# One attention stage alone, or beside the other eight stages of its neighbours' images

## The diff under test

Two images and more are now under way at once. While attention of image n runs, the same five engine programs also hold the later stages (convolution to filter) of image n-1 and the first stages (statistics, coordinates, table) of image n+1. HBM scratch (indices, weights, tables, padded attention output) has two slots that alternate. The loop has four trips of two images; before it the first stages of image 0 run alone, after it the later stages of image 7.

Each stage's engine programs have become generators that yield the place, in their own items, of what they issue next. `Pace` turns that place into a time in units of attention groups, by a start and a rate of each stage, and the attention program of each engine calls `upto` four times a group: what is due up to then is issued there. So every engine has one fixed order in which stage work stands in the quarters between attention's own blocks. A stage's start less the start before is the number of groups beside which it stands. Stages follow one another; each waits (`begin`) for what the one before left.

```diff
+class Pace:
+    def __init__(self, eng, plan, engine, pos):
+        self.running = []
+        for stage, t0, rate, after in plan:
+            program = stage.get(engine)
+            if program:
+                it = program(eng, pos[stage["pos"]], after)
+                self.running.append([t0 + next(it) * rate, it, t0, rate])
+    def upto(self, now):
+        while self.running:
+            first = min(self.running, key=lambda r: r[0])
+            if first[0] > now:
+                return
+            x = next(first[1], NEVER)
+            if x == NEVER:
+                self.running.remove(first)
+            else:
+                first[0] = first[2] + x * first[3]
...
+RATES = {"st": .5, "cv": .68, "co": 1.25, "dc": .85, "tb": 1.1, "pl": .48, "sp": .4, "sf": 1.0, "fi": .65}
+STARTS = {"st": .8, "cv": 10.2, "co": 22.5, "dc": 34.2, "tb": 51.0, "pl": 70.5, "sp": 102.6, "sf": 110.2, "fi": 114.5}
...
-        img = ctx.enter_context(nc.Fori(0, B))
+        run_alone(nc, plan("st", "co", "tb"), {"head": {"image": 0, "slot": 0}})
+        with nc.Fori(0, PAIRS) as m:
+            for p in range(2):
...
+                run_together(nc, at, here, plan("st", "cv", "co", "dc", "tb", "pl", "sp", "sf", "fi"), pos)
+                clear(nc, sems)
+        run_alone(nc, plan("cv", "dc", "pl", "sp", "sf", "fi"), {"tail": {"image": B - 1, "slot": 1}})
```

The gathers are POOL's only DMAs now; all other loads and stores are issued by SP:

```diff
+    def gpsimd(self, pool, pos, pace):
+        for n in range(NGROUP):
+            pace.upto(n - 1)
+            pool.wait_ge(self.idx_loaded[n % IS], (n // IS + 1) * 16)
+            if n > 1:
+                pool.wait_ge(self.samples_used, n - 1)
+            for i in range(GATHERS):
+                pool.indirect_dma_start(self.G[n % 2][:, i, :, :].rearrange("p a c -> p (a c)"), None, entries[i % HEADS],
...
+    def vector(self, dve, pos, pace):
+        for n in range(NGROUP + 2):
+            w, u, v = n, n - 1, n - 2
+            if 0 <= u < NGROUP:      # bias, maxima of group u
...
+            pace.upto(n)
+            if w < NGROUP:           # multiply and add the samples of group w
...
+            pace.upto(n + .25)
+            if v >= 0:               # divide, group v
...
+            pace.upto(n + .5)
+            if v >= 0:
+                dve.wait_ge(self.y_ready, v + 1)
+                dve.scalar_tensor_tensor(part, self.y_ps.rearrange("p (i w) -> p i w", i=WS), c["pb"][:, 0:1], part, ALU.add, ALU.add).then_inc(self.y_used, 1)
...
+            pace.upto(n + .75)
```

More of the change, by code:

```diff
@@ L269, in tensor @@
[L269 to L277 removed]
+    raw_ready = m.sem("raw_ready")
@@ new lines, in zero_attention, with _ @@
+def zero_attention(nc, at, tidy):
+    with nc.Block() as block:
+        @block.vector
+        def _(dve):
+            for i in range(VS):
+                dve.memset(at.vals[i][:, :, :, :], 0.0)
+            dve.memset(at.Qm[:, :, :, :], 0.0).then_inc(tidy, 1)
+            dve.wait_ge(tidy, 1)
+            for i in range(VS):
+                for p2 in range(2):
+                    last = dve.memset(at.vals[i][p2 * Q:(p2 + 1) * Q, p2, :, HD:NV], 1.0)
+            last.then_inc(tidy, 1)
+            dve.wait_ge(tidy, 2)
```

2632 lines of the change are left out of this document (1317 added, 1315 removed).

## The program it belongs to

```python
x = x + _L0_conv_ref(_gn(x), ...)   # window attention, keys and values sampled at moved places
x = x + _L1_conv_ref(_gn(x), ...)   # x rounded to 0..255, 3x3 convolution with rounded weights
x = x + _L2_conv_ref(_gn(x), ...)   # 8x8 cosine transform, divided, rounded, clipped to -128..127
x = x + _L3_conv_ref(_gn(x), ...)   # strip pooling, 1x1 convolution, strip filters of 11 and 7 taps
```

## Where the time went without the edit

| what | us |
|---|---|
| median of three executions | 37832.95 |
| lowest, highest | 37764.13, 37851.18 |
| the profiled execution | 37777.4 |
| its span, first to last instruction | 37775.6 |
| POOL's gathers, busy (line 580) | 16634.9 |
| DVE busy | 18878.7 |
| PE busy | 20362.3 |

### One profiled run, no edit

How to read it: one execution, slowest core, us unless ns; L and a number is a source line. 1 busy time by engine, 2 the same in 40 slices (tenths; PEclk the granted TensorE clock), 3 DMA queues, 4 the chain that set the end, 5 groups by cost and what they waited for, 6 DMA issues and landing times. The chain is left out here.

```text
span 37775.6 us, 369378 instructions
## 1 busy us (share of the span) xinstructions
PE 20362.3 (54%) x107136; PEld 16420.8 (43%) x107136; DVE 18878.7 (50%) x31384; ACT 12882.1 (34%) x31912; POOL 18257.1 (48%) x18756
## 2 busy tenths in 40 slices
PE   4445744457444574445744457444574445844457
PEld 3333733337333364333633336333463333733337
DVE  5445454454544545445554455544555445554454
ACT  1333313333133331333413334133341333413334
POOL 3774137741377413774137741377413774137741
PEclk7667776677666777667866678766787667866678
DMA  4223342233422335223342233422334223342233
GB/s 139 65 64 106 125 144 65 64 106 125 143 65 63 106 117 152 65 63 106 126 145 65 63 106 125 146 65 63 107 129 143 64 64 106 128 142 64 65 105 129
DMA packets 1870391, 3810.70 MB, mean 101 GB/s; under 512 B 552353, under 2 KB 1090977, under 8 KB 1734177
## 3 DMA queue, kind: packets, MB, share of 16 engines
q0 software_dynamic: 708608, 1880.24, 18.1%
q1 hardware_dynamic: 1140256, 1785.90, 16.3%
q10 hardware_dynamic: 20480, 134.23, 1.4%
HBM read 2413.57 MB, written 1385.17 MB: 101 GB/s over the span
## 5 line engine op out<-in xcount | busy, mean ns | idle before, releaser
L580 POOL DMA_INDIRECT at_G<-table,at_idxg x16384 | 16634.9, 1015 | 5106.8 <-issue 5005.1
L736 DVE TENSOR_TENSOR at_M<-at_G,at_wtsc 128x2048 f32<-128x2048 f32 x1024 | 2348.3, 2293 | 5498.6 <-DMA at_G<-table,at_idxg 5497.1
L594 ACT ACTIVATE at_KM<-at_bank,at_headmask 128x256 f32<-128x256 f32 x4096 | 1612.5, 475 | 9460.6 <-PE at_bank L636 7883.2
L636 PE MATMUL at_bank<-at_ident,at_keys 128*128 128x128 f32 x2048 | 676.0, 434 | 7139.2 <-DVE at_keys L745 7139.2
L609 ACT ACTIVATE at_E<-at_S,at_mx 128x64 f32<-128x64 f32 x16384 | 4019.2, 333 | 1443.4 <-DVE at_mx L718 1422.4
L710 DVE TENSOR_TENSOR at_S<-at_bank,at_bias 128x512 f32<-128x512 f32 x2048 | 1319.4, 686 | 5498.5 <-PE at_bank L650 5498.5
L636 PEld LDWEIGHTS at_bank<-at_ident,at_keys 128*128 128x128 f32 x2048 | 296.1, 204 | 7522.9 <-issue 7522.9
L650 PE MATMUL at_bank<-at_KM,at_Qm 128*128 128x256 f32 x8192 | 3277.4, 569 | 483.4 <-ACT at_KM L594 483.1
L650 PEld LDWEIGHTS at_bank<-at_KM,at_Qm 128*128 128x128 f32 x8192 | 2316.2, 298 | 1229.7 <-ACT at_KM L594 772.4
L667 PE MATMUL at_bank<-at_vals,at_PT 128*128 128x68 f32 x16384 | 2080.6, 280 | 1030.2 <-DVE at_S L710 1021.3
L667 PEld LDWEIGHTS at_bank<-at_vals,at_PT 128*128 128x128 f32 x16384 | 1964.5, 196 | 1440.1 <-issue 1428.0
(11 more groups left out here) (233 smaller groups left out, 39955.7 us busy)
## 6 DMA issues: line engine op xcount, KB each, us to landing
table<-tb_T SPq DMA_DIRECT2D x2048, 256.0 KB, 3.0
at_G<-table,at_idxg POOLq DMA_INDIRECT x16384, 2.6
cv_xr<-x_padded SPq DMA_DIRECT2D x256, 640.0 KB, 9.4
st_x<-in_x SPq DMA_DIRECT2D x256, 512.0 KB, 11.7
tb_x<-in_x POOLq DMA_DIRECT2D x256, 512.0 KB, 7.4
at_x<-in_x SPq DMA_DIRECT2D x256, 512.0 KB
x_padded<-at_x ACTq DMA_DIRECT2D x256, 512.0 KB, 5.1
x<-cv_x POOLq DMA_DIRECT2D x256, 512.0 KB, 7.6
```

The lines of the kernel that those rows point to most:

```text
L580: pool.indirect_dma_start(G[j % 2][:, i, :, :].rearrange("p a c -> p (a c)"), None, entries[i % HEADS], bass.IndirectOffsetOnAxis(ap=idxg[ ...
L594: last = act.activation(KM[:, :, h, :], kt_ps.rearrange("p (w k) -> p w k", w=GP), ACT.Copy, scale=headmask[:, h:h + 1])
L636: mm = pe.transpose(kt_ps[:, p * P:(p + 1) * P], keys[u.j % 2][:, p, :], ident[:, :])
L736: dve.tensor_tensor(M[:, :, :, :].rearrange("p n a c -> p (n a) c"), G[w.j % 2][:, :, :, :].rearrange("p n a c -> p (n a) c"), weights.rea ...
```

## On the chip

Change in run time: -19.1%.

The changed kernel takes 30,573 us (median of 4 runs, 30,564 to 30,594) against 37,832 before: a ratio of 0.8085, with a 95% interval of 0.8071 to 0.8099. The forecast was 29,160, so 1413 us are missing. The profiled execution took 30,594, with a span of 30,592.

What follows compares the result with a forecast made beforehand. POOL was taken as the floor, DVE and PE within 15%, with waits between in-order programs added: 3377 us a round, 27,016 for eight, plus 2144 running alone, 29,160 us; range 25,000 to 33,500.

Steps and rivals of the forecast that it cites:

- second price: VectorE's last instruction of a group waits for PE's projection: 4.6 us plus PE's quarter of stage work less DVE's.
- first price: VectorE instructions hold up POOL's gathers in attention: POOL needs 22.5 us a unit, 25.5 beside coordinates.
- third price: Pooling beside attention, a chain of its own and the largest term: 32.1 units at 27.5 us, 883 us a round.
- The three waits: VectorE in a pooling unit waits 1.7 us for ACT's copies, 3.8 for the next mean, 5 for the projection.
- channels drift against the quarters: Pooling: 0.48 of a unit each, so not every unit has all three waits; 27.5 us taken, between 22.5 and 30.4.
- DMAs are costed at nothing: All stages: loads and stores add no time; if their cover fails by 3 us a unit, 60 us a round.
- The 32 us: Filter unit beside attention, set by PE: 22.4 us at full clock, 40 at 0.56; 32 taken, 333 us.
- POOL-bound: Rival: waits fall in slack and POOL stays the bound; 2750 us a round, 24,150 in all; chance 0.13.
- POOL held in full: Rival: all VectorE work on SBUF operands adds its length to POOL; 3460 us a round, 29,800; no chance given.
- Lockstep: Rival: channels or banks pass engines in turn, overlap saves half the stages' 1984 us; 3700 a round, 31,700; chance 0.14.
- PE at 1.2 GHz: Rival: PE stays at the low clock, 28.5 us a unit plus waits; 38.2 ms with 6.2 us waits; chance 0.05.
- The signs: Expected: gathers' mean 1.05 to 1.2 us, DVE busy about 2320 a round, clock lowest in filter, pooling units above table's.

Runs made afterwards that it cites:

- e3: Changed kernel with PE projecting a group before, not after, the dot products and queries of the next group: 29,774 us, ratio 0.7891 to the kernel before.
- e6: Changed kernel with 8 of the 16 gathers of every group left out, and gather buffers zeroed once: 30,202 us (2 runs).
- e12: Changed kernel with VectorE's strips 0.54 of a channel behind its mean in the plan, not 0.35: 30,572 us, ratio 0.8101 to the kernel before.
- e5: Changed kernel with e1, e2 and e3 together, and in pooling ACT copying channel k's sums out behind channel k+1's copies: 28,010 us, ratio 0.7407.
- e9: e5 with VectorE's strips 0.54 of a channel behind its mean in the plan, not 0.35: 27,521 us, ratio 0.7274 to the kernel before.
- e11: e9 with PE's projection, and ACT's copying for it, ahead of the stage work only in groups beside pooling: 27,159 us, ratio 0.7203.
- e2: Changed kernel with PE, in pooling, transposing channel k+1 before summing channel k back, not after: 30,225 us, ratio 0.8011 to the kernel before.
- e7: Changed kernel with pooling left out of the rounds, still run once behind the last round: 27,565 us (one run).
- e1: Changed kernel with SP storing a filter batch one batch earlier, ahead of the loads before it in its queue: 29,276 us, ratio 0.7762.

## Looking back

### Why the prediction was right, and where it was not

**The mechanism was right in the main.** POOL, VectorE and PE within 15% of one another as floors, and in-order waits on top: seven of nine stages came within 1.6 us of the forecast unit, six within 0.9. The wait named as the second price, before the addition to `at_x`, is the first in the list, 921 times and 5.2 us on average; in the fourth round it was 4.0 us a unit in convolution, 4.0 in transform and 5.2 in pooling, where 5.1, 4.5 and 5 were worked out. What it was worth was not known then: e3 took 2057 us of it away for 799.

**The first price was too high, and the earlier trace rows were read too far.** Gathers took 1038 ns on average, not 1050 to 1200. One that starts inside line 1412 is held as in the earlier trace rows:

```profile
12508.56 2.28 DVE L1412 TENSOR_TENSOR at_M<-at_G,at_wtsc 128x2048 f32<-128x2048 f32 x1
12509.06 2.61 POOL L1266 DMA_INDIRECT at_G<-table,at_idxg  x1 [0.30 <-issue]
...
12510.88 1.23 DVE L1416 TENSOR_TENSOR at_M<-at_M 128x1024 f32<-128x1024 f32 x1
12511.98 0.95 POOL L1266 DMA_INDIRECT at_G<-table,at_idxg  x1 [0.30 <-issue]
```

It ended 0.83 us behind that instruction. The working let this happen in every group; it happened 451 times in 1024 groups, and in 545 groups POOL stood and waited for this very line to free a buffer. The working also reads that the next addition (740, now 1416) did not stop a gather, though it prices 0.6 us for it. Rows 4 and the rows above can't tell: their gather starts 1.1 us into the 1.23 of the addition, and its 0.95 us reach as far by themselves. Of the gathers that started inside line 1416, the 545 that began 0.7 us into it took 1.34 us, so they too ended 0.8 us behind it; the 459 that began at 1.1 took 0.95. Stage work held them as well: all 64 that started in convolution's line 470 took 1.9 us on average, all 70 in transform's line 690 1.7. In sum, sixteen gathers in a group start 1.345 us apart on average, 21.5 us a group against the 22.5 taken. The Trainium skill, SBUF — State Buffer, "Who interferes with whom", says that a VectorE instruction with two SBUF inputs contends with a GpSimd instruction that reads SBUF; the trace agrees for line 1412 and for line 1416. The 25.5 us for coordinates was put on POOL. It was the projection's wait: e3 alone brought these units to 22.0, half the gathers (e6) only to 23.6. So the nearness of that forecast (23.9) is luck.

**The failed step of the largest size is the third price, pooling at 27.5 a unit.** 32.2 was measured: 4.7 x 32.1 = 151 us a round, 1200 of the 1432 us. The three waits were the right ones. Two steps failed. One is the size of the summing, taken as 2.8 us from the earlier trace rows. Beside attention it took 4.9 us a channel, the mean of all 512 in the rounds, against 3.0 in the kernel before. The granted clock inside the summings was 0.60, against 0.99 before; the stage's mean of 0.80 hides that. Half a channel's summing:

```profile
13224.53 1.22 PE L867 MATMUL kc_ring<-kc_ident,pl_R 128*128 128x128 f32 x4 [3.52 <-DVE pl_R L903]
...
13225.55 1.98 PE L871 MATMUL kc_ring<-kc_strips,pl_R 128*128 128x133 f32 x8
```

The other is the sentence that channels drift against the quarters, by which 30.4 became 27.5. Not every unit had all three waits: in the fourth round VectorE waited for 25 projections in 33 units, and for 52 means and 28 copies of ACT in 64 channels. But the waits that came were longer than in the working, and per unit they made 5.2, 5.4 and 2.8 us, as much as or more than the upper end had (5, 4.4 and 1.7). The 17.3 us in which VectorE is busy (570.3/33), these 13.4 and some 1.5 of other gaps make the unit. The experiments show how the waits hang together: strips later gave nothing alone (e12) and 1.7 us a unit on top of e5 (e9), and with the order of PE (e11) the unit goes to 26.5. The summing then took 3.4 us, at 0.89 inside it; how much of the gain is the waits' and how much the clock's was not separated. What holds the rest, 26.5 against 20.9 with no pooling at all, is open; so is how much the ring of three banks costs in the rounds, since no banks are left to try more.

**The filter failed by the sentence that DMAs are costed at nothing.** No wait for a load stands among VectorE's five longest; the place of a store in SP's queue cost 10.4 us a unit. The 32 us came from the clock of 0.56 in the earlier trace rows, taken as the stage's own. With the store earlier the unit is 25.2 at 0.95. So the 32 was some 7 us too long for PE and lacked 13 for the store, and that it came within 6.4 is luck. These 6.4 us are 67 a round, 530 in all; the other seven stages and the ends of the rounds were shorter than forecast by nearly as much. The eight filters of the kernel before show clocks from 0.56 to 0.76, so 0.56 was the lowest of them; the cause there was not tried.

**Outside the rounds** the head took 650 of the 677 us worked out with the constants. The lone last stages took 1684 against 1467: pooling 782 instead of 486 and the filter 349 instead of 328, convolution and transform 362 instead of 465. Pricing them by the earlier trace rows overlooked that the changed stages run through shared banks in another order: two changes of order (e2, e5) brought pooling alone to 527.

**The rivals.** POOL-bound: refuted by e6. POOL held in full: its 3460 a round is near the measured 3532, and it is wrong all the same, by the gathers' mean and by e6; a total that fits shows no cause. The reason given against it, that one of four instructions held a gather, does not hold, as said above. Lockstep: its total of 31,700 is nearer to 30,573 than the forecast is. By stages it does not hold: six stages had units within 0.9 us of the forecast, and the filter's excess went with a store. In pooling its price is what was seen (11.3 us a unit in e7 make 373 us a round, of the 486 that the stage took alone before). But loosening the chain, which brought the stage alone from 782 to 527 us, gave at most 2.5 us a unit of it. PE at 1.2 GHz: the clock was 0.785 over the span, and 0.62 to 0.64 only in statistics, coordinates and taps, which give PE little to do.

**The signs.** The longest waits stood where they were looked for, before the addition to `at_x` and before pooling's means and strips, with the store's among them. DVE was busy 2213 us a round (17,702/8), not 2320. The clock was not lowest in the filter (0.75) but in taps, coordinates and statistics. The forecast's own ends, 26,500 and 32,000, are called 2.3 us a unit either way; 2.3 us in 1040 units make 26,770 and 31,550; both pairs hold the result.

### What to carry to other kernels

When two programs are merged in program order on each engine, each wait has to be priced with everything queued behind it, and PE's work on such a chain at the clock that it has there: 0.60 in the summings, where the stage's mean was 0.80. A wait that repeats should be priced at its upper end: here drift between the two programs left its mean as long. Look at a store's place in its issuing queue as at any other instruction: behind a load that waits for the next batch it cost 8.8 us a batch here (114 us in 13 waits), ahead of it the wait was gone. Taking away one of the waits of pooling's chain showed little; more came with the others gone.

### What the runs showed of the hardware

A wait of another engine can be paid a second time through TensorE's clock. In the changed kernel's filter twelve products take 2.9 to 3.0 us behind the longest waits (56 of 56 in the rounds) and 1.6 at the median where PE did not wait (368):

```profile
14426.76 2.96 PE L1130 MATMUL kc_ring<-kc_filt,fi_z 128*128 128x133 f32 x12 [6.16 <-DVE fi_o L1158]
```

```profile
14464.76 1.55 PE L1130 MATMUL kc_ring<-kc_filt,fi_z 128*128 128x131 f32 x12
```

Moving one store raised the granted clock of the filter beside attention from 0.75 to 0.95, a mean between the two levels of 1.2 and 2.4 GHz that lies near the higher one. The Trainium skill, TensorE: Matmul & The Clock Gate, "HAM oscillation — how this bites in real kernels", describes matmul loops that fall back to the low clock at every wait for a DMA; the trace agrees, though here PE waited for VectorE and only VectorE for the DMA.

A low clock also comes without waits. In e9 the lone filter, with the store moved, ran at the lower level for 203 us in which PE was never idle (columns as in the earlier trace rows); in e1 the same stage rose to the higher level 16 us after its first product. No run here shows why:

```profile
27302.00:27505.00 203.00, 203.00 (x941) 203.00 (x940) 55.50 (x79) 23.28 (x39) 0.00 (x0) 0.50 0.47 153
```

A gather that starts inside line 1412 or 1416, both with two inputs in SBUF, ends no sooner than some 0.8 us behind the instruction. Started 0.1 us into line 1412's 2.28 it takes 3.0 us, started 1.2 us into it 1.9, and started 0.7 us into line 1416's 1.23 it takes 1.34. Started 1.1 us into line 1416 it takes its usual 0.95, since that reaches as far.
